# Sixteen picks a body, masked messages in PSUM, and one tile in twelve groups fetched row by row by SyncE

**Trace summary.** How to read it: one execution, slowest core, us unless ns; L and a number is a source line. 1 busy time by engine, 2 the same in 40 slices (tenths; PEclk the granted TensorE clock), 3 DMA queues, 4 the chain that set the end, 5 groups by cost and what they waited for, 6 DMA issues and landing times.

```text
span 3707.2 us, 51553 instructions
## 1 busy us (share of the span) xinstructions
PE 2939.1 (79%) x15108; PEld 2072.0 (56%) x15108; DVE 2573.0 (69%) x5725; ACT 1080.7 (29%) x1687; POOL 2777.4 (75%) x2943
## 2 busy tenths in 40 slices
PE   3898788887877878778878787888787888888875
PEld 2666555555555555555555555555555555555553
DVE  7788667666676766666667676666666666676664
ACT  1333223222232322323223232232323223232222
POOL 7777777777777777777777777777777777777774
PEclk9999889898898888888888889988988888898887
DMA  7121121111111121111111211121111211111111
GB/s 168 36 46 35 37 46 37 39 35 43 40 37 39 35 47 35 37 40 41 42 35 37 46 37 40 35 46 36 37 39 35 48 35 37 39 41 42 34 30 27
DMA packets 328736, 154.48 MB, mean 42 GB/s; under 512 B 215582, under 2 KB 281151, under 8 KB 328470
## 3 DMA queue, kind: packets, MB, share of 16 engines
q0 software_dynamic: 93856, 96.30, 11.8%
q1 hardware_dynamic: 232774, 54.48, 7.1%
q10 hardware_dynamic: 1840, 0.34, 0.1%
HBM read 141.26 MB, written 9.62 MB: 41 GB/s over the span
## 4 chain that ended last, share of the span: by engine, by line
POOL 67%; issue 22%; DVE 5%; PE 3%; DMA 1%; POOLq 1%; ACT 0%; DVEq 0%; ACTq 0%; SPq 0%
POOL edge_in L489 67%; PE pick_ps L1082 1%; DVE pair L782 1%; DVE masked L777 1%; DVE every L775 1%; PE z_ps L1047 1%; DVE z_ps L764 0%; DMA node_terms<-lot_T 0%; DMA edge_in<-in_x_dram,src_i 0%; DVE rows_T L814 0%; DVE edge_in L750 0%; PE pick_ps L1014 0%; PE in_ps L1023 0%; PE agg_ps L1060 0%; POOLq L508 0%
## 5 line engine op out<-in xcount | busy, mean ns | idle before, releaser
L489 POOL DMA_INDIRECT edge_in<-in_x_dram,src_i x2933 | 2776.2, 947 | 895.6 <-issue 890.3
L1082 PE MATMUL pick_ps<-parts,rows_T 128*128 128x512 f32 (+1 forms) x4992 | 1569.3, 444 | 0.0
L1082 PEld LDWEIGHTS pick_ps<-parts,rows_T 128*128 128x128 f32 x4992 | 955.5, 211 | 483.0 <-issue 311.6
L1023 PE MATMUL in_ps<-ident,edge_in 128*128 128x128 f32 x3128 | 503.7, 314 | 606.4 <-DMA edge_in<-in_x_dram,src_i 606.3
L1023 PEld LDWEIGHTS in_ps<-ident,edge_in 128*128 128x128 f32 x3128 | 404.4, 161 | 702.5 <-issue 550.1
L569 ACT COPY in_T<-in_ps 128x1024 f32<-128x1024 f32 x391 | 395.8, 1012 | 1179.3 <-PE in_ps L1023 1163.6
L577 ACT ACTIVATE z_ps<-z_ps,zero_col 128x512 f32<-128x512 f32 x391 | 258.8, 662 | 1162.4 <-DVE z_ps L764 1162.4
L764 DVE TENSOR_TENSOR z_ps<-z_ps,b_rep 128x512 f32<-128x512 f32 x391 | 271.6, 695 | 433.0 <-PE z_ps L1047 432.1
L1047 PEld LDWEIGHTS z_ps<-w_bd,h_T 128*128 128x128 f32 x3128 | 468.8, 221 | 28.2
L1047 PE MATMUL z_ps<-w_bd,h_T 128*128 128x128 f32 x3128 | 471.2, 300 | 0.0
L1041 PE MATMUL z_ps<-in_T,w_in 128*64 128x512 f32 x782 | 422.6, 622 | 1.2 <-ACT in_T L569 1.2
(11 more groups left out here) (101 smaller groups left out, 1540.1 us busy)
## 6 DMA issues: line engine op xcount, KB each, us to landing
edge_in<-in_x_dram,src_i POOLq DMA_INDIRECT x2933, 2.4
ea<-in_edge_attr_dram SPq DMA_DIRECT2D x48, 512.0 KB, 4.5
w_in<-node_terms SPq DMA_DIRECT2D x391, 12.0 KB
node_terms<-h_T SPq DMA_DIRECT2D x12, 256.0 KB, 2.4
node_terms<-lot_T SPq DMA_DIRECT2D x12, 256.0 KB, 2.3
y<-in_x_dram SPq DMA_DIRECT2D x15, 192.0 KB
term<-node_terms SPq DMA_DIRECT2D x15, 192.0 KB
out_dram<-y SPq DMA_DIRECT2D x15, 192.0 KB, 2.3
```

The lines of the kernel that those rows point to most:

```text
L489: pool.indirect_dma_start(out=edge_in[:, to_slot, t, XS], out_offset=None, in_=x[:, :], in_offset=bass.IndirectOffsetOnAxis(ap=indices[:, ...
L1023: last = nc.tensor.transpose(in_ps[:, t // HT, t % HT * P:(t % HT + 1) * P], edge_in[:, s, t, :], ident[:, :])
L1082: last = nc.tensor.matmul(pick_ps[r][:, 0:(b - a) * H], rows_T[:, i % 2, c, :], parts[:, j, a:b, :].rearrange("p k f -> p (k f)"), start=( ...
```

**Old kernel.**

| what | value |
|---|---|
| median of 3 runs | 3707.48 us |
| the profiled execution | 3709.15 us, span 3707.2 us |
| TensorE matmul busy | 2939.1 us, 79% |
| VectorE busy | 2573.0 us, 69% |
| GpSimd busy | 2777.4 us, 75% |
| ScalarE busy | 1080.7 us, 29% |
| mean granted clock of TensorE | 0.889 |

**Task.**

```python
src, dst = edge_index                      # 400,000 edges, sorted by dst; 12,500 nodes, 64 features
m_in = concatenate([x[src], x[dst], edge_attr], axis=-1)     # 64 + 64 + 16
h = silu(m_in @ W1 + b1)
messages = silu(h @ W2 + b2)
agg = segment_sum(messages, dst, num_segments=12500)
x = layernorm(x + silu(concatenate([x, agg], axis=-1) @ W3 + b3))
```

**Change tried.** The picked tiles of a body go from 12 to 16. The masked messages are written back over the messages in PSUM (after their sum has been taken) instead of into an SBUF tile, and the second reduction reads them there. In every twelfth group, from 12 to 384, one more tile is left out by GpSimd: SyncE loads its 128 indices into SBUF, takes 12 of them (8 in the last step) into registers in each of the 11 steps before, and issues one transfer for each row, `x[index]`, 256 bytes. TensorE waits for these rows before it transposes the group. TensorE also waits for the pick before to be read ahead of the first piece of a second round.

```diff
-    PER_BODY = 12
+    PER_BODY = 16
...
+    SPAN = S
+    ROWS = -(-P // (SPAN - 1))
+
+    def fetched(g):
+        return g % SPAN == 0 and 0 < g <= BODIES * B
+
+    def fetched_tile(v):
+        return T - 1 - (v % B in BODY_OF)
+
     def tiles_of(g):
-        return TT if g == FULL else T - picked(g)
+        return TT if g == FULL else T - picked(g) - fetched(g)
...
+            def load_row_indices(k, j):
+                g = k * B + (j + 1) * SPAN
+                sp.dma_start(row_i[0:1, j, :], src_v[bass.ds(g, 1), :, fetched_tile((j + 1) * SPAN)],
+                             allow_slow_non_contiguous=True).then_inc(s_row_i[j], 16)
+
+            def fetch_rows(k, u):
+
+                j, n = u // SPAN, u % SPAN * ROWS
+                rows = range(n, min(n + ROWS, P))
+                if n == 0:
+                    sp.wait_ge(s_row_i[j], k * 16 + 16)
+                    sp.nop(nofuse=True)
+                sp.load(row_regs[0:len(rows)], row_i[0:1, j, rows.start:rows.stop])
+                for reg, r in zip(row_regs, rows):
+                    of = sp.snap(reg, min_val=0, max_val=N - 1)
+                    sp.dma_start(edge_in[r:r + 1, 0, fetched_tile((j + 1) * SPAN), XS], x[bass.ds(of, 1), :]).then_inc(s_fetched[j][r % 2], 16)
...
                     load_window(k * B + (u + NW), u % NW)
+                    if u % SPAN < SPAN - 1:
+                        fetch_rows(k, u)
+                    elif u < SPAN:
+                        load_row_indices(k, u // SPAN + 1)
+                    elif not last:
+                        load_row_indices(k + 1, 0)
...
-                        refill(k, v, T - ((v % B) in BODY_OF))
+                        refill(k, v, T - ((v % B) in BODY_OF) - fetched(v))
...
-                nc.vector.tensor_mul(masked[:, :].rearrange("p (c a f) -> p c a f", a=2, f=H),
-                                     z2_ps[:, :].rearrange("p (c a f) -> p c a f", a=2, f=H),
+                dve.wait_ge(s_every, done(k, v))
+                messages = z2_ps[:, :].rearrange("p (c a f) -> p c a f", a=2, f=H)
+                nc.vector.tensor_mul(messages, messages,
                                      beyond[:, v % 4, :].rearrange("p (a c) -> p c a", a=2).unsqueeze(3).to_broadcast([P, HT, 2, H])
                                      ).then_inc(s_masked, 1)
                 dve.wait_ge(s_masked, done(k, v))
-                nc.vector.tensor_reduce(pair[:, v % 2, 1, :], masked[:, :].rearrange("p (k f) -> p f k", f=H),
+                nc.vector.tensor_reduce(pair[:, v % 2, 1, :], z2_ps[:, :].rearrange("p (k f) -> p f k", f=H),
                                         AX.X, ALU.add).then_inc(s_other, 1)
-                dve.wait_ge(s_every, done(k, v))
                 dve.wait_ge(s_other, done(k, v))
...
+                if fetched(v):
+                    for odd in range(2):
+                        pe.wait_ge(s_fetched[v // SPAN - 1][odd], (k + 1) * (P // 2 * 16))
                 transpose_tiles(v % S).then_inc(s_in_T, 1)
...
+                if (r, c) == (1, 0) and not (isinstance(k, int) and n == 0):
+
+                    pe.wait_ge(s_picked, n * ROUNDS)
```

More of the change, by code:

```diff
@@ L160, in gnn_layer @@
         base_bc = sb("base_bc", [P, Q * P])
+        row_i = sb("row_i", [1, B // SPAN, P], I32)
         base_i = sb("base_i", [1, Q * P], I32)
@@ L190, in gnn_layer @@
         beyond = sb("beyond", [P, 4, T])
-        masked = sb("masked", [P, C])
         every = sb("every", [P, H])
@@ L233, in gnn_layer @@
         s_ea = [sem(f"ea_loaded{q}") for q in range(RING)]
+        s_row_i = [sem(f"row_indices_loaded{j}") for j in range(B // SPAN)]
+        s_fetched = [[sem(f"rows_fetched{j}_{o}") for o in range(2)] for j in range(B // SPAN)]
         s_tail = sem("tail_src_loaded")
@@ L421, in _ @@
                 sp.wait_ge(s_noded[n], 16 * len(BANKS[n::2]))
+            row_regs = [sp.alloc_register(f"row{i}") for i in range(ROWS)]
             with sp.If(general == 0):
+                load_row_indices(0, 0)
                 for g in range(NW):
```

**Effect.** Faster: a run takes 3.3% less time than it did.

The change takes the kernel from 3708.5 us (median of 4 runs, 3707.32 to 3710.17) to 3584.66 us (median of 4, 3583.73 to 3585.14). The ratio is 0.9665, with a 95% interval of 0.9649 to 0.9682: 3.35% faster, 123.8 us. The profiled execution has a span of 3581.9 us and a mean granted clock of 0.944 (0.889 before).

The account below looks back on a forecast made before the run. The prediction took GpSimd's gathers to bound the kernel: 96 fewer at 1.25 us save 120 us, with TensorE's 8.9 us a group just fitting under GpSimd's 9.06. With a few us added for stalls it forecast 3592 us, range 3578 to 3650.

Parts of the forecast that it names:

- A gather removed: GpSimd's gather queue: each gather removed saves 1.25 us as long as no other engine takes over; 96 removed save 120 us.
- TensorE was to need 8.9 us a group: TensorE's loop with 16 picks: 8.9 us a group, just inside GpSimd's 9.06, a margin of 2%.
- 7.65 us for the loop as it was: TensorE's matmul instructions before the change: 1133 ran in 225 us from 175 us on, 7.65 us a group at clock 0.98.
- 1.2 us for four more picks: TensorE: four more picks in 24 groups, each about 7.4 us of matmul, add 1.2 us a group.
- the ring: The stretch from 175 us, where the ring was taken as still full, gave TensorE's 7.65 us a group.
- the 7.4 us: TensorE's matmul time for one pick at clock 0.98, taken from 8.2 us at the mean clock.
- Less waiting was to raise the clock: TensorE: less waiting should raise its clock, helping 8.9 us a group fit; no size given.
- VectorE was to be about even and off the path: VectorE: 64 more picks against a second reduction that may fall from 1024 to 680 ns; about even, off the path.
- If only TensorE fell short: TensorE's loop at 9.3 us a group instead of 8.9: the kernel ends near 3650 us, still faster.
- A few us were added for stalls: TensorE against GpSimd: the margin is 2%, so a few us were added to the forecast for stalls.
- SyncE was to issue 12 rows in 4.7 us: SyncE's row transfers: 316 ns each plus an estimated 70 ns of register work, about 4.7 us plus register loads, of 9.06.
- The feared way to end slower: SyncE: over 0.8 us a row means over 10 us a group, late windows and rows, about 3850 us; slower had chance 0.09.

**Why the prediction was right, and the step that missed.**

The main cause of the 123.8 us is that GpSimd, which set the pace of the kernel before (67% of the chain of waits), has 96 indirect gathers fewer at 1.25 us each, 120 us. Two runs show it: with the tiles that SyncE fetches row by row given back to GpSimd, 32 gathers more, the kernel took 3622.8 us, 38 us more; with 12 picks instead of 16, 64 gathers more, it took 3663.8 us, 79 us more. That is 1.19 and 1.24 us a gather. The gain can only be had because the loop of TensorE and VectorE was made short enough at the same time, and that is what writing the masked messages (VectorE's product of messages and mask) to PSUM does: with these put back in SBUF, and the gathers as few as in the change, the kernel took 3666.5 us, 82 us more.

Point by point:

- A gather removed was to be worth 1.25 us, 96 of them 120 us: right. The gathers ended 122 us sooner, the kernel 124 us.
- TensorE was to need 8.9 us a group, and GpSimd 9.06. The number was right: the picks of 16 bodies took 213.5 us a body, 8.90 us a group. But it came out by luck, since its working holds for the slow reduction (1024 ns, reading SBUF), and with that one left in place 16 picks took 9.09 us a group. The sum was 0.2 us short, and the faster reduction, which the sum put at nothing, gave 0.2 us back.
- The terms of that sum, 7.65 us for the loop as it was and 1.2 us for four more picks, were each off. The 7.65 us were read from 175 to 400 us, where the ring was said to be still full; TensorE waited 15.2 us for rows there, about 0.5 us a group. And the four picks were priced by their matmuls alone. The wait in that stretch, and the transposes (eight to a group) of the first 24 groups in the kernel before (12 picks) and with 16 picks, the mask in SBUF as before:

```profile
PE in_ps L1023 <- DMA edge_in<-in_x_dram,src_i: 15.2, 7, 3.4
...
99.00:265.00 166.00, 26.85 (x192) 22.89 (x192) 0.98 0.17 36
...
98.00:301.00 203.00, 26.30 (x192) 23.43 (x191) 0.95 0.19 35
```

- In these 24 groups, where neither kernel waited for rows, four picks cost 203 - 166 = 37 us, 1.5 us a group and not 1.2. The later bodies are slower than the first, 9.1 us a group with the mask in SBUF against 8.5; what makes them so was not pursued.
- A pick took 7.4 us of matmul, at a mean clock of 0.944; the 7.4 us were forecast for 0.98. Less waiting was to raise the clock: right. The mean granted clock rose from 0.889 to 0.944.
- VectorE was to be about even and off the path: this is the step that missed. Even it was not: VectorE's busy time went from 2573.0 to 2756.3 us. Its share of 64 picks is 286 us (2469.8 us with 12 picks and all else as in the change), and the mask in PSUM alone, on the kernel before, saved 100 us. And it is on the path: TensorE waited 332 us for VectorE's pairs, against 85 us before, and 0.34 us more of VectorE a step, with the mask back in SBUF, lengthened the loop from 8.90 to 9.09 us a group and the kernel by 82 us. That VectorE had to be relieved as well was not seen. On the kernel before, 16 picks alone took 3664.7 us, a gain of 47 us where counting 64 gathers would give 80, and adding the row transfers to that gave nothing (3666.5 us).
- If only TensorE fell short, at 9.3 us a group, the kernel was to end near 3650 us, still faster. That price was too low: at 9.09 us a group the profiled run already took 3656 us. The loop starts at 107 us and 59 us follow the last pick, so 9.3 us a group would give, by an estimate from these figures, 107 + 384 x 9.3 + 59 = 3737 us, slower than before. The 3850 us for over 10 us a group is too low in the same way.
- A few us were added for stalls (4.5 us): not needed. TensorE waited 4.1 us for gathered rows in the whole run.
- SyncE was to issue 12 rows in 4.7 us plus register loads, of 9.06: right. Twelve rows took 4.89 us, the load of their indices into registers 0.76 us, 5.7 us together. The feared way to end slower, over 0.8 us a row, was 0.41 us.

Now the two limits stand side by side. With 32 more gathers left out and nothing put in their place, so that old rows were summed, the kernel took 3576.9 us, 8 us less and not 40. By these runs the next gain has to come from both sides at once.

**What to carry to other kernels.**

When one engine's queue sets the pace, count what a removed item is worth, and then ask for the pace of the loop that is next in line, taken from a stretch in which that loop did not wait for the first engine; the smaller gain of the two is what you get. A part of a change that is worth next to nothing by itself (3705.4 us against 3711.3, with the masked messages in PSUM as the only change) can be worth 82 us beside the others, so parts of such a change are not judged one at a time. A loop that runs over two engines is priced by both: work taken from the second one counts, even where the first looks 87% busy.

**What the runs showed of the hardware.**

A reduction that reads every 64th float of a partition took 1024 to 1034 ns from SBUF and 691 ns from PSUM, with the same shape and count; the multiply ahead of it took 679 to 681 ns writing to SBUF and 699 ns writing to PSUM. The Trainium skill (SBUF — State Buffer, the section "Door 1: The DMA port swizzle") says that SBUF is read in lines of 16 bytes and that each access to a new line pays a penalty. By that rule this pattern, with 256 bytes from one float to the next, pays each time. The slow read from SBUF fits that, but no run here varies the stride, so the cause is not shown; what the rows show is that the same pattern took 0.34 us less from PSUM.

A transfer of one 256-byte row, its address in a register, kept SyncE for 0.41 us with a register move beside it; 12 indices went from SBUF into registers in 0.76 us. SyncE thus placed 128 rows in about 11 x 0.76 + 128 x 0.41 = 61 us of its own time, where GpSimd's gather of 128 rows takes 1.25 us. It pays only because SyncE had the time to spare. With 12 picks and these transfers, TensorE waited for such rows in three places, 19.6 us in all, early in the run, where it went through its first groups fastest.

The granted clock of TensorE fell behind its pauses. Windows of 2 us in the kernel before (stretch, length, busy and count by engine, clock, DMA share, GB/s):

```profile
1564.00:1566.00 2.00, 0.29 (x2) 0.00 (x0) 1.86 (x4) 0.00 (x0) 1.70 (x2) 1.00 0.19 39
1566.00:1568.00 2.00, 0.47 (x3) 0.50 (x4) 1.27 (x2) 0.00 (x0) 1.39 (x3) 0.66 0.08 21
1568.00:1570.00 2.00, 2.00 (x12) 1.58 (x11) 0.00 (x1) 0.50 (x1) 1.46 (x2) 0.50 0.14 29
```

TensorE is nearly idle in the first two, waiting for rows, and when it starts again it has 1.2 GHz (0.50), the lower of its two levels. With fewer pauses the mean clock was 0.944, and a pick fell from 8.2 to 7.4 us: waiting had made TensorE look slower than it is. The mean clocks alone account for a fall to 8.2 x 0.889 / 0.944 = 7.7 us; where the rest comes from was not pursued. Nor does the mean clock follow the waits closely: with the row transfers given back to GpSimd, TensorE waited 129 us for rows instead of 4 and 257 us for pairs instead of 332, and the clock was 0.950.
